# Constant matmuls without a reader ahead of eight waits of TensorE, in a two-layer decoder kernel

**Profiler page.** How to read it: one execution, slowest core, us unless ns; L and a number is a source line. 1 busy time by engine, 2 the same in 40 slices (tenths; PEclk the granted TensorE clock), 3 DMA queues, 4 the chain that set the end, 5 groups by cost and what they waited for, 6 DMA issues and landing times.

```text
span 955.8 us, 20114 instructions
## 1 busy us (share of the span) xinstructions
PE 747.7 (78%) x6951; PEld 406.4 (43%) x6973; DVE 596.6 (62%) x1878; ACT 473.7 (50%) x739; POOL 248.9 (26%) x464
## 2 busy tenths in 40 slices
PE   2788888999995538866749988898999529999940
PEld 1233333444443414434412333333334329999940
DVE  2568886667665714346348977877886445555566
ACT  1147676555565312415505766666656326666620
POOL 2346533423110201000401132232200062304223
PEclk8589999999997755767757999999999759999985
DMA  5444643544220222000622222222200611212212
GB/s 137 99 121 122 175 128 88 165 115 114 58 86 1 67 68 52 3 0 17 182 50 71 79 55 78 74 66 56 71 20 3 263 51 54 77 48 75 63 48 63
DMA packets 70696, 75.54 MB, mean 79 GB/s; under 512 B 20048, under 2 KB 58960, under 8 KB 69968
## 3 DMA queue, kind: packets, MB, share of 16 engines
q1 hardware_dynamic: 65640, 58.95, 21.7%
q0 software_dynamic: 4800, 15.04, 5.6%
q10 hardware_dynamic: 168, 0.39, 0.2%
HBM read 50.66 MB, written 23.13 MB: 77 GB/s over the span
## 4 chain that ended last, share of the span: by engine, by line
PE 60%; DVE 16%; ACT 6%; POOL 6%; issue 5%; DMA 5%; SPq 2%; ACTq 0%; POOLq 0%; DVEq 0%
PE PS L614 12%; PE PS L682 11%; PE PS L1880 8%; PE PS L631 7%; DVE MS L786 5%; PE PS L1890 4%; PE PS L329 3%; PE PS L621 2%; PE PS L698 2%; ACT X L1119 2%; POOL experts_x L1792 2%; PE PS L1053 1%; DVE CX L806 1%; ACT BIG L744 1%; PE PS L176 1%
## 5 line engine op out<-in xcount | busy, mean ns | idle before, releaser
L744 ACT ACTIVATE BIG<-PS 128x1024 f32<-128x1024 f32 (+2 forms) x288 | 259.1, 905 | 176.6 <-PE PS L682 75.7
L786 DVE TENSOR_REDUCE MS<-PS 128x2 f32<-128x512 f32 (+2 forms) x448 | 248.3, 591 | 125.8 <-PE PS L631 68.2
L614 PE MATMUL PS<-BIG 62*128 62x256 bf16 (+1 forms) x1088 | 201.3, 278 | 71.4 <-DVE MS L786 17.7
L621 PE MATMUL PS<-BIG 64*128 64x256 bf16 (+1 forms) x1088 | 186.4, 270 | 1.1 <-DMA BIG<-MT 1.0
L682 PE MATMUL PS<-BIG,VA 128*32 128x256 f32 (+1 forms) x2176 | 166.8, 381 | 5.1 <-ACT OT L736 5.1
L614 PEld LDWEIGHTS PS<-BIG 62*128 62x128 bf16 x1088 | 68.2, 95 | 218.6 <-issue 106.0
L1880 PE MATMUL PS<-OT,VA 128*128 128x128 f32 x736 | 96.2, 278 | 0.4 <-ACT OT L1937 0.4
L1880 PEld LDWEIGHTS PS<-OT,VA 128*128 128x128 f32 x736 | 91.0, 195 | 0.7 <-ACT OT L1937 0.7
L857 POOL CAST MB<-MS 128x16 bf16<-128x16 f32 (+1 forms) x72 | 14.3, 198 | 279.0 <-DVE MS L786 147.9
L682 PEld LDWEIGHTS PS<-BIG,VA 128*32 128x32 f32 x2176 | 44.0, 109 | 76.1 <-issue 63.0
L1932 ACT COPY VA<-BIG 128x1024 f32 x46 | 48.1, 1046 | 42.3 <-PE PS L1880 40.8
(11 more groups left out here) (241 smaller groups left out, 1027.0 us busy)
## 6 DMA issues: line engine op xcount, KB each, us to landing
rows_q<-parts SPq DMA_DIRECT2D x32, 192.0 KB, 2.3
rows_k<-parts SPq DMA_DIRECT2D x32, 192.0 KB, 2.6
BIG<-rows_q SPq DMA_DIRECT2D x64, 96.0 KB
BIG<-in_ex_w SPq DMA_DIRECT2D x3, 2048.0 KB, 13.0
BIG<-rows_k SPq DMA_DIRECT2D x62, 96.0 KB
BIG<-rows_q SPq DMA_DIRECT2D x64, 64.0 KB
BIG<-rows_k SPq DMA_DIRECT2D x62, 64.0 KB
OT<-experts_x SPq DMA_DIRECT2D x46, 64.0 KB, 1.8
```

What stands on the lines that cost most here:

```text
L614: return nc.tensor.matmul(bank[:, first:first + kw], g.Q6[b.buf][rows, u, qt * P:(qt + 1) * P], g.K6[b.buf][rows, u, 0:kw], start=start, s ...
L621: return nc.tensor.matmul(g.bank[2 * (v % 2) + a][:, core.offset[kt]:core.offset[kt] + n], g.K6[b.buf][rows, v, kt * P:(kt + 1) * P], g.Q6 ...
L744: nc.scalar.activation(g.PT[v // 2 % 2][:, 2 * (v % 2):2 * (v % 2) + 2, 0:w], g.bank2[v % 2][:, :, 0:w], ACT.Exp, scale=SCALE).then_inc(se ...
L786: nc.vector.tensor_reduce(g.MS[:, 0:n, a, u], self.ring_bank["mx", step, a][:, 0:n * w] .rearrange("p (n k) -> p n k", n=n), axis=AX_X, op ...
```

**Timings so far.**

- median of 3 runs: 958.8 us (956.9 to 960.4)
- time of the profiled execution: 957.58 us
- its span: 955.8 us
- instructions: 20114
- mean granted clock of TensorE: 0.86 of full speed
- PE busy: 747.7 us (78%), 6951 matmuls
- PEld busy: 406.4 us (43%), 6973 weight loads
- DVE busy: 596.6 us (62%)
- ACT busy: 473.7 us (50%)
- POOL busy: 248.9 us (26%)

**Task.**

```python
x = _layernorm(x + _L0_attn_ref(x, ...))
x = _layernorm(x + _L0_xattn_ref(x, ctx_1024, ctx_1024))
x = _layernorm(x + _L0_ffn_ref(x, ...))      # top 64 of 256, attention, gated FFN
x = _layernorm(x + _L1_attn_ref(x, ...))     # + Gaussian bias
x = _layernorm(x + _L1_xattn_ref(ctx_1024, ctx_1024, x, mask, ...))
x = _layernorm(x + _L1_ffn_ref(x, ...))      # 8 experts, top 2
```

**Modification.** A helper issues n matmuls of the identity (128 x 128) with the constant table (128 x 512, bf16) into a PSUM bank that nothing reads before it is next written. It has no wait and raises no semaphore. It is called at eight places of the PE stream, each time just ahead of a wait: 16, 14, 9, 15, 13, 14, 36 and 22 times, 139 matmuls in all, each with its weight load. Nothing else changes.

```diff
--- before.py
+++ after.py
@@ -1123,6 +1123,8 @@
 
     def turn_x(self, pe, c):
         g, nc = self.g, self.g.nc
+        if self.scatter and c == 0:
+            g.keep_busy(7, 16)
         pe.wait_ge(*self.normed.at(c + 1))
         if self.streamed:
             g.line.bank7(pe, self.xt_ready.at(c + 1))
@@ -1209,6 +1211,7 @@
             mask.turn(pe, i, g.bank[4 + i])
         pe.wait_ge(*mask.copied.at(4))
         keys.tensor(pe, lambda c: None)
+        g.keep_busy(7, 14)
         pe.wait_ge(*self.ranked.at(1))
 
         pe.wait_ge(*keys.v_ready.at(NC))
@@ -1226,6 +1229,7 @@
                 last = nc.tensor.transpose(g.bank[n // 4][:, (n % 4) * P:(n % 4 + 1) * P],
                                            self.G[:, k, 2 * p:2 * p + 2, :].rearrange("p b r -> p (b r)"), g.ident[:, :])
         last.then_inc(self.g_turned.sem, 1)
+        g.keep_busy(7, 9)
         pe.wait_ge(*self.hidden.at(1))
         for p in range(self.NP):
             last = nc.tensor.transpose(g.bank[5][:, p * P:(p + 1) * P], self.HN[:, p, :], g.ident[:, :])
@@ -1309,6 +1313,7 @@
             last = nc.tensor.matmul(g.bank[6][:, p * P:(p + 1) * P], g.CXT[:, 0, p * P:(p + 1) * P], g.w("f0_o"),
                                     start=True, stop=True)
         last.then_inc(self.attended.sem, 1)
+        g.keep_busy(7, 15)
         pe.wait_ge(*self.h2.at(1))
         for p in range(self.NP):
             last = nc.tensor.transpose(g.bank[7][:, p * P:(p + 1) * P], self.HN[:, p, :], g.ident[:, :])
@@ -1449,6 +1454,7 @@
                 last = nc.tensor.matmul(g.bank[7][:, n * 2 * H:(n + 1) * 2 * H], self.C[:, c % 2, t * P:(t + 1) * P],
                                         g.upz[:, :], start=True, stop=True)
             last.then_inc(self.pz.sem, 1)
+        g.keep_busy(5, 13)
         pe.wait_ge(*self.rows_ready.at(2))
         for n in range(NT):
             bank = g.bank[5 + n // 8].bitcast(BF16)
@@ -1911,6 +1917,7 @@
             if after:
                 gate(after)
 
+        g.keep_busy(6, 14)
         pe.wait_ge(*self.table.at(1))
         pe.wait_ge(*self.weights_in.at(48))
         turn_x(Batch(0))
@@ -2122,6 +2129,11 @@
         self.depth_q, self.depth_k = place["depth_q"], place["depth_k"]
         self.upper_bf, self.ones_bf = place["upper_bf"], place["ones_bf"]
 
+    def keep_busy(self, bank, n):
+
+        for _ in range(n):
+            self.nc.tensor.matmul(self.bank[bank][:, :], self.ident_bf[:, :], self.causal_q[:, :], start=True, stop=True)
+
     def w(self, name):
         return self.W[:, WEIGHTS.index(name), :]
 
@@ -2339,6 +2351,7 @@
                 pe.wait_ge(*split_f0.r1_ready.at(2))
                 pe.wait_ge(*split_f0.v_ready.at(1))
             ready()
+            g.keep_busy(7, 36)
             line.tensor(pe, core_f0.items)
 
             def ready():
@@ -2357,6 +2370,7 @@
                 pe.wait_ge(*split_a1.v_ready.at(NC))
                 pe.wait_ge(*gauss.copied.at(2))
             ready()
+            g.keep_busy(4, 22)
 
             def side(step):
                 for c in range(NC):
```

**Predicted.** PE sleeps in waits and works cold behind them, mostly on the path. Gains of 0.3 + 2.35 + 2.45 + 0.3 + 1.0 = 6.4 us took 957.6 to 951.2 us profiled, median 952.4 us; range 947 to 960 us.

**Effect.** Run time went down by 1.1%.

The changed kernel took 947.9 us (median of 4 runs, 940.6 to 950.2), the kernel before 957.9 us in the same comparison (953.2 to 960.4). The ratio is 0.9892, 95% interval 0.9854 to 0.993: 10.3 us faster, between 7 and 14. Forecast were 952.4 us and a gain of 6.4 us. The profiled execution took 947.13 us with a span of 945.3 us, 10.5 us less than before's 955.8.

The account below looks back on a forecast made before the run.

Parts of the forecast that it names:

- the signs named for a right forecast: Profile after: fillers 0.22 to 0.43 us apart, L176 near 1.9, L1319 near 5.7, L1231 and L1314 near 0.66 us.
- the signs named for a wrong one: Profile after: clock of 0.5 over L176 or L1319, or no idle time at L614, releaser unchanged and PE late.
- 14 before L1220: Ranks, room 6.9 us: fillers take 3.1 us, leave a 3.8 us pause; gain 0.3 us, possible 0 to 1.9.
- 9 before L1231: Head of f0, room 3.4 us: L1231 saves 0.45 us, L176 1.90 us; gain 2.35, bounds -0.5 and 2.4.
- 36 before f0's attention: Room 13.4 us: at full clock fillers end after 7.9 us, then 5.5 us pause lowers the clock; gain 0.
- 15 before L1314: Room 5.6 us: L1314 saves 0.46 us, L1319 2.0, L1325 unchanged; gain 2.45, bounds -0.9 and 2.5.
- 16, 0.3; 13, 0; 22, 0: Gains in us: 16 before first L1134, 0.3; 13 before L1455, 0; 22 before second pipeline, 0.
- 14 before the experts: Room 5.96 us: L1880's first eight save 1.0 us if the clock is up; bounds 0 and 2.
- The Trainium skill's rule on transposes: Full clock doesn't engage for transposes; by it the sum would lack 0.9 us of turns; the prediction held a row against it.
- the long high clock in f0's attention: Rival: clock stays up from 355 us on through f0's attention, saving another 5.3 us and more: 947.1 us; chance 0.07.
- The overshoot: Rival: fillers run at 0.43 us each past their releases, 6.9 us late in all, 965.7 us; chance 0.09.
- The clock falls again before the work: Rival: even 1.5 us pauses with a hand-over lower the clock; some 1.5 us gained, 957.3 us, no change; chance 0.21.

Follow-up runs that it names:

- e1: Changed kernel with all 139 fillers kept, each writing 8 columns instead of 512: 956.3 us, ratio 0.9989 to the kernel before.
- e7: Changed kernel with 30 instead of 22 fillers ahead of the second pipeline and two in each of its first ten steps: 946.6 us, ratio 0.9902.
- e9: Changed kernel plus five and four fillers in two short waits at the head of the bias stage: 944.2 us, ratio 0.9854.
- e10: e9 plus 54 fillers ahead of f0's attention and three of 256 columns in each of its first ten steps: 941.3 us, ratio 0.983.
- e11: The changed kernel, unchanged, measured again in a later group: 948.8 us against 955.8 us before, ratio 0.9916.
- e3: Changed kernel without the 9 fillers ahead of L1231 and the 15 ahead of L1314, other six places kept: 952.9 us, ratio 0.995.
- e6: Changed kernel with 54 instead of 36 fillers ahead of f0's attention and three of 256 columns in each of its first ten steps: 948.0 us.
- e2: Changed kernel with only the 9 fillers ahead of L1231 and the 15 ahead of L1314: 949.1 us, ratio 0.9913.
- e5: Changed kernel with counts sized for full clock (24 ranks, 11 hidden, 15 h2, 24 norm, 13, 54 f0's attention, 30 second pipeline, 14): 944.3 us.
- e8: Changed kernel with e5's counts and the fillers inside steps of e6 and e7 together: 945.5 us, ratio 0.9893.
- e12: Changed kernel with all counts 0 but the 14 ahead of the experts: 954.6 us, ratio 0.9978 to the kernel before.
- e4: Changed kernel with all eight filler counts doubled: 956.6 us, ratio 0.9997 to the kernel before.

**Why the prediction was right, and where its sum was off.**

The direction and the mechanism held: the clock is what changed (e1), and it came back within the fillers. The range held narrowly, with 947.9 us against its lower end of 947. The gain was 10.3 us (8.0 in the second measurement) where the sum had 6.4. Of the signs named for a right forecast, L1319 near 5.7 us, L1231 and L1314 near 0.66 us and the fillers' spacing came; L176 at the head of f0 near 1.9 us did not (3.68), and its low clock was one of the signs named for a wrong one. Counted from L1220, f0's attention came 2.5 us sooner where 2.6 was forecast, but that is luck: 1.7 of it stem from the ranks, priced at 0.3, and 0.8 from the place priced at 2.35. Point by point, with the stages of the table:

- *14 before L1220, taken at 0.3, bound 1.9.* 1.7 us in the profiles of after, e7, e9, e10 and e11, 0.7 in e3 and 0.3 in e6. The step that was off is "pauses of 3.8 us rarely" survive. A pause of 3.87 us was survived at full clock in five of the seven profiles with these 14; in e3 the same pause was not survived in full (L1223 took 3.02 us), nor a shorter one of 3.61 us in e6 (3.42 us). I had taken the falls seen in three waits as a law for a pause behind other work.
- *9 before L1231, 2.35.* 0.8 in the split of the kernel after, 2.3 in e2. I had forecast a pause of 1.4 us or less, and it was 1.77. The step that was off is its neglect of the place before, which brings the clock up sooner and shortens L1220 and L1226 (3.1 instead of 5.1 us), so that more of the wait is left. That pauses of 1.4 us survive held: 1.18 us (e2) and 1.34 us (e5, e8) did.
- *36 before f0's attention, 0.* As forecast: 7.9 us, a pause of 5.2, the clock low from there on, f0 no shorter (49.6 us, against 48.2 to 49.4 in before, e1, e2 and e12, which lack them or their work). The whole wait bought nothing.
- *15 before L1314, 2.45.* The fillers took 4.6 us (4.8 forecast) and left 0.75. Gate and up gained 2.2 us (2.0 forecast). The largest error is behind it: "L1325 then starts as now, behind a 2.1 us hand-over: no change". The clock stayed full through that hand-over, L1325 gained 1.1 us, and L1343 a further 1.5, of which 0.8 reached the end of norm. 4.15 us from L1319 on. In e5, e6, e8 and e10 the clock did fall there, so this part depends on how the clock stands.
- *16, 0.3; 13, 0; 22, 0.* 16: nothing, the pause was 2.8 us; norm took 30.71 us in e2 without them and 30.72 with them. 13: they ran mostly low (12 in 4.75 us) and still fitted with 0.2 us to spare; the turns gained 0.85 us. Load is 0.6 us shorter here and in e11, but in e3, whose turns were as fast, it is 0.5 us longer than before, so its gain isn't shown to be theirs. 22: a pause of 2.3 us, a clock of 0.61 over the 13.8 us behind it (before had 0.50 over 14.3 us); the pipeline took 266.4 and 268.9 us in two profiles of the same kernel, against 269.4, 266.8, 267.8 and 269.3 in before, e1, e2 and e12, so no gain can be named.
- *14 before the experts, 1.0, bound 2.* 2.2 us. The term was too small: it counted the first eight instructions of L1880 alone. The turns and the next sixteen ran low in part, too (2.49 us in before and 3.47 in e1, against 2.13), which makes the head of the stage 1.5 us dearer than in the kernel after in the profile of before and 2.5 in that of e1.

The list adds up to 1.7 + 0.8 + 4.15 + 0.6 (load) + 2.2 = 9.45 us, less 0.2 in h2, against 10.3 us measured (7 to 14). That they agree so well is in part choice: the same two profiles also differ by 1.0 us in f0 and 0.8 in bias to the loss of the kernel after, and by 3.0 us in the pipeline to its gain, and none of these is shown to come from the fillers. What other profiles bear out is 1.7 + 0.8 + 4.15 - 0.2 + 2.2 = 8.65 us.

Turns took 0.66 us at full clock and 1.12 at the low one in the kernel after too (L1235, L1136). The Trainium skill's rule on transposes (TensorE: Matmul & The Clock Gate, Part 4) doesn't agree with these rows as far as the speed of a turn goes. Whether turns alone would bring the clock up, no run here shows. The Trainium skill's figure of about 131 ns per matmul of 512 columns (the same page, "Back-to-back issue gap") was not reached: the 35 fillers of 7.93 us took 0.22 us each at full clock. (By it they would have ended at 0.6 of the time, not at two thirds.)

Of the rivals, the one that was closest is the long high clock in f0's attention: it didn't come by itself (0.50 as before) but is worth 3.7 us when it is brought about (e6), less than the 5.3 I gave it. The overshoot is real at twice the counts (e4) and cost nothing that can be seen at the given ones; the 13 before L1455 came nearest, with 0.21 us to spare in the kernel after and no idle time in e3. "The clock falls again before the work" came true at three of the eight places in the kernel after: at L176 behind the 9, behind the 16, and at the 36. At the 22 it fell within the thin first steps.

**What to carry over.**

Look at the dense work behind each wait: 36 fillers ahead of thin work brought nothing here, 15 ahead of gate and up brought the most. Then look at the pause that the fillers leave at the full-clock rate, since the first place that raises the clock makes the next ones run short: ahead of `hidden` nine left 1.77 us and lost L176, eleven left 1.34 us and kept it. But longer isn't better everywhere. With the counts raised at five places (e5) the time couldn't be told from the kernel after, and with all of them doubled (e4) the whole gain was gone. Short waits in a stage with small matmuls can be worth more than long ones: nine fillers in two waits of 1.1 and 1.4 us gave 4.6 us, about half of what 139 had given. And take a second profile of the same kernel before a stage's gain is believed.

**What the runs showed of the hardware.**

- A pause of 3.87 us was survived at full clock (ranks, five of seven profiles), and one of 3.61 us in e6 was not; in the split of the kernel after a pause of 1.77 us, a turn of 0.66 us and a hand-over of 0.78 us brought the clock down. A hand-over of 2.12 us was survived in the kernel after and not in e5. The length of the pause alone doesn't decide.
- In the bias stage of the kernel after PE counts as busy for 13.5 of 14.9 us at a clock of 0.56. With nine fillers in its two waits the clock was full over the 15 us from 457 us in e9 and in e10. Without them it came up once, 4 us into the stage, in e5. So a high busy share doesn't go with a full clock by itself.
- Up to L1220 the same work, fillers in one wait aside, took from 321.6 to 330.4 us in 14 profiles. The two that were there first (e3, e11, by 324.5 us) had a mean clock of 0.77 over the first 60 us, the twelve others 0.66 to 0.74. Among the eight with 0.69, a later fall goes with the start of L1220, too: before, e5 and e6 kept full clock from 100 to 200 us and were there by 327.4 us; e4 and e7 had one slice of 10 us at 0.83 and came at 328.8 to 329.8 us, e1, e9 and e12 had two and came at 330.0 to 330.4 us. The instructions up to there are the same. Two kernels that differ by 2 us are better told apart by their stages than by single times.
